# Sixty-three transposes of the identity in TensorE's three gaps ahead of the feed-forward net, in an eight-core transformer block

## The chip, the cores and the metric

The kernel runs on the 8 cores of one Trainium2 chip (two dies of four cores). Each core computes 256 of the 2048 query tokens; the cores exchange nothing. The metric is the device time of the slowest core in microseconds, lower is better. Beside it stands the profile of one execution, whose own time was taken as well.

## The reference

One transformer block in float32, with 16 heads of 64, on x of (2048, 256) and a context of (1601, 192):

```python
x = _attn(_ln(x, g1, b1), _ln(x, g1, b1), Wq1, Wk1, Wv1, Wo1, bo1) + x
x = _attn(_ln(x, g2, b2), context, Wq2, Wk2, Wv2, Wo2, bo2) + x
x = _geglu_ff(_ln(x, g3, b3), Wp, bp, Wf, bf) + x
```

`_attn` projects q, k and v, takes softmax(q k^T / 8) v in each head and projects the result with Wo. `_geglu_ff` computes h = x Wp + bp (2048 columns), splits it in a and gate, and returns (a * gelu(gate)) Wf + bf.

## The kernel before

Each core works through 16 units: unit u is a pair of heads, units 0 to 7 of the self-attention, 8 to 15 of the attention over the context. A unit goes over its keys in tiles of 128 (16 tiles, or 13 for the context). For a tile TensorE multiplies keys with queries (`scores`, L744 and L750, with operands split in a high and a low part), ScalarE takes the exponential (L956), TensorE multiplies with the values (L764), and GpSimd adds up the probabilities (L717). Between these, an order written out by hand (`PLACES`, `BETWEEN`) places jobs for the next unit: keys, queries, row maxima, values. Every engine runs its own list in that order and waits on semaphores.

What matters here is the end, where nothing is left to put between. After the last tile of unit 15 the list `BETWEEN["end"]` gives TensorE three jobs, `sum y ln.2`, which `work_job` (L787) issues:

- **sum** (L860): the products of the probabilities' sums with a block of ones, 8 matmuls, shown as 16 records, since each of these float32 matmuls leaves two records in the trace. VectorE then takes the reciprocal (L1163) and normalises the output (L1166).
- **y** (L868): the output projection of the last pair of heads, 2 matmuls in 4 records. VectorE adds it to the residual (L1172), takes mean and variance (L1073, L1076), ScalarE the root (L941), VectorE the reciprocal (L1080) and the normalised rows (L1083).
- **ln 2** (L874): 4 transposes of the normalised rows, one record each. ScalarE scales them into `ctx_hi` (L1029), then into `xq_t` (L1033), and VectorE subtracts the two into `ctx_lo` (L1135).

Then comes the feed-forward net. For each of 8 blocks f of 128 hidden columns TensorE computes gate and up (L930): 12 matmuls of 128x256, one record each, of which two in each half need `ctx_lo`; the others need only `ctx_hi`. ScalarE takes the GELU (L1060), VectorE multiplies and splits the result (L1215, L1092, L1094), and TensorE multiplies the hidden block with Wf (L911, 6 matmuls) two blocks later. The gate of block f >= 2 waits for the hidden block f-2 (`hidden_done`). The first gate is written into `max_banks[0]`, a PSUM bank that the row maxima used until unit 14 and that nothing uses between.

TensorE's queue is in order: what is issued ahead of y, ln or the first gate is done ahead of it.

Of the kernel before, what the change touches and what calls it, by code (L numbers as in the profile page):

```python
# [11 lines left out]
P = 128  # L12
# [22 lines left out]
UNITS = 2 * PAIRS  # L35
# [401 lines left out]
def xattn_block(nc, x, ctx, cols, bias, wqk, wv, wo, wp, wf, out):  # L437
# [5 lines left out]
    with stack:  # L443
        def sb(name, shape, dtype=FP32, within=stack):
            return within.enter_context(nc.sbuf_tensor(name, shape, dtype))
# [32 lines left out]
        ident = sb("ident", [P, P])  # L478
# [50 lines left out]
        def psum(name):  # L529
            return stack.enter_context(nc.psum_tensor(name, [P, BANK], FP32))  # L530

        score_banks = [psum(f"scores{n}") for n in range(2)]
        max_banks = [psum(f"max_scores{n}") for n in range(3)]
# [63 lines left out]
        def work_of(job):  # L597
            return work_banks[bank_of[job]]
# [14 lines left out]
        def _(sp):  # L613
# [25 lines left out]
            for step in STEPS:  # L639
                for job in step.jobs:  # L640
                    if job[0] == "k":
                        _, T, j = job
                        start, width = LAYERS[layer_of(T)].key_chunks[j]
                        sp.wait_ge(hi_ready, COUNTS.split[job] + 1)
# [36 lines left out]
        def _(pool):  # L681
# [11 lines left out]
            for step in STEPS:  # L693
                for job in step.jobs:
                    if job[0] == "split":
                        _, g, c = job
                        k = DIM_TILES * g + c

                        pool.wait_ge(xn_hi_ready, k + 1)
                        cut = slice(g * BANK, (g + 1) * BANK)  # L700
                        nc.gpsimd.tensor_tensor(xn_lo[:, c, cut], probs[:, k % RING, :],
                                                xn_hi[:, c, cut].bitcast(FP32), ALU.subtract).then_inc(xn_lo_ready, 1)
                if step.tile is None:
                    continue
                u, t = step.tile
                if not 0 < t < added_tiles(u):
                    continue
                g = tile_number(u, t)
                rows = LAYERS[layer_of(u)].tile_keys[t]
                acc = sums[0:rows, u % 2, :]  # L710
                if t == 1 and u >= 2:

                    pool.wait_ge(work_ready, number["sum", u - 2] + 1)
                if t > 1:
                    pool.wait_ge(sums_added, adds_through(u, t - 1))
                pool.wait_ge(probs_ready, g + 1)
                nc.gpsimd.tensor_tensor(acc, probs[0:rows, (g - 1) % RING, :] if t == 1 else acc,  # L717
                                        probs[0:rows, g % RING, :], ALU.add).then_inc(sums_added, 1)

        @block.tensor  # L720
        def _(pe):
# [48 lines left out]
            def max_pair(job):  # L770
# [6 lines left out]
                for a in range(2):  # L777
                    n = COUNTS.max_number[job] + a
                    if n >= 3:
# [2 lines left out]
                                     k_both[T % 2][a][:, start:start + width],  # L782
                                     start=True, stop=True).then_inc(max_ready, 1)

            def work_job(job, unit_tiles):
                kind, work = job[0], work_of(job)

                if uses[job] > 1:
                    pe.wait_ge(taken(job), uses[job] - 1)
# [2 lines left out]
                if kind == "turn":  # L792
                    _, g, c = job
# [12 lines left out]
                elif kind == "k":  # L806
                    _, T, j = job
# [12 lines left out]
                elif kind == "v":  # L820
                    _, Q, n = job
# [59 lines left out]
            for step in STEPS:  # L881
                if step.tile is not None:
                    scores(*step.tile)
                    tiles += 1
                for job in step.jobs:
                    if job[0] == "max":
                        max_pair(job)
                    elif job[0] in WORK:
                        work_job(job, tiles)
                    elif job[0] == "pv":  # L890
                        for tile in behind:
                            weighted_values(*tile)
                        behind = []
                if step.copy_out is not None:
                    for tile in behind:
                        weighted_values(*tile)
                    behind = []
                if step.tile is not None:
                    behind.append(step.tile)


            pe.wait_ge(ff_weights_ready, FF_PIECES)
            pe.wait_ge(ff_input_hi, 1)
            pe.wait_ge(out_copied, UNITS)
# [34 lines left out]
        def _(act):  # L939
# [19 lines left out]
            def job_part(job):  # L959
# [28 lines left out]
                act.wait_ge(work_ready, number[job] + 1)  # L988
                if kind == "turn":
                    _, g, c = job  # L990
                    k = DIM_TILES * g + c
                    if k == 0:
# [283 lines left out]
```

## Time and profile before

| | us |
|---|---|
| median of 3 runs | 568.79 |
| lowest and highest | 567.87, 568.84 |
| the profiled execution's own time | 567.39 |
| its span, on its slowest core (core 4) | 565.1 |
| spans of the 8 cores | 562.8 to 565.1 |
| TensorE busy on that core | 529.2 (94%) |

The span runs from a core's first instruction to its last. The program is 94% TensorE. TensorE has two clock levels here, 1.2 and 2.4 GHz; the profile gives the share that was granted, 1.00 for 2.4 GHz and 0.50 for 1.2 GHz. Before the first change of level that was recorded the profile shows 1.00, whatever the level was; there the duration of the instructions has to be read. A matmul's end is modelled, and the next may start before it: in a row of several, the duration covers the first start to the last end.

### The profile page before, as it was taken

How to read it: one execution, taken by the hardware profiler on the slowest of the kernel's cores; microseconds unless marked ns; L12 is line 12 of the kernel's file. 1: busy time of each engine (PE TensorE's matmuls, PEld its weight loads, DVE VectorE, ACT ScalarE, POOL GpSimd, SP SyncE). 2: the span in 40 equal slices, each digit the busy share in tenths (PEclk: the TensorE clock that was granted, in tenths of full speed). 3: DMA queues.
4: the chain of work that ended last, by engine and by line, in shares of the span. 5: the costliest groups of instructions: out<-in, count | busy, mean ns of one | idle time of the engine just before them, and what ended most of it. 6: DMA issues, size and time to landing. Idle time of an engine off the chain costs nothing.

```text
span 565.1 us, 9649 instructions; the slowest of 8 cores (562.8 to 565.1 us)
## 1 busy us (share of the span) xinstructions
PE 529.2 (94%) x3550; PEld 420.7 (74%) x3550; DVE 375.4 (66%) x659; ACT 301.3 (53%) x574; POOL 291.4 (52%) x228
## 2 busy tenths in 40 slices
PE   0599999999999999999999999999999999999778
PEld 0478877877877778787777977787878787776467
DVE  3886566657666574765847376578868677788844
ACT  1455547465473645646455447565564646566531
POOL 5150573746637465464877003756657475578500
PEclk9999999999999999999999999999999999999969
DMA  8522302113030130302211022031211272110000
GB/s 211 165 57 57 75 20 57 38 48 76 2 78 25 50 74 11 94 2 70 53 36 35 0 66 60 29 77 25 64 37 50 73 239 69 25 45 11 1 1 20
DMA packets 21052, 31.40 MB, mean 56 GB/s; under 512 B 3085, under 2 KB 13454, under 8 KB 20750
## 3 DMA queue, kind: packets, MB, share of 16 engines
q1 hardware_dynamic: 21006, 30.79, 21.2%
q8 instruction: 29, 0.48, 0.4%
q14 instruction: 17, 0.14, 0.1%
HBM read 15.53 MB, written 0.26 MB: 28 GB/s over the span
## 4 chain that ended last, share of the span: by engine, by line
PE 87%; DVE 7%; ACT 2%; DMA 2%; issue 1%; SPq 0%; DVEq 0%; ACTq 0%
PE attn_out L764 19%; PE work L818 12%; PE scores L744 11%; PE work L831 11%; PE max_scores L781 9%; PE scores L750 9%; DVE part_max L1107 3%; PE work L868 2%; PE work L842 2%; PE scores L831 2%; PE max_scores L930 2%; DMA v_sb<-x 2%; PE work L860 1%; PE scores L911 1%; DVE stats L1073 1%
## 5 line engine op out<-in xcount | busy, mean ns | idle before, releaser
L717 POOL TENSOR_TENSOR sums<-sums,probs 128x512 f32<-128x512 f32 (+1 forms) x194 | 252.6, 1302 | 111.6 <-ACT probs L956 104.0
L956 ACT ACTIVATE probs<-scores 128x512 f32<-128x512 f32 (+1 forms) x232 | 136.9, 598 | 118.0 <-PE scores L750 98.7
L1107 DVE TENSOR_REDUCE part_max<-max_scores 128x1 f32<-128x512 f32 (+2 forms) x256 | 146.7, 626 | 41.5 <-PE max_scores L781 40.3
L744 PE MATMUL scores<-q_hi,k_both 128*128 128x256 f32 (+1 forms) x464 | 132.4, 308 | 0.7 <-ACT probs L956 0.7
L750 PE MATMUL scores<-q_lo,k_one 65*128 65x256 f32 (+1 forms) x464 | 120.9, 283 | 0.3 <-DMA q_lo<-max_rows 0.2
L1158 DVE TENSOR_TENSOR k_both<-work,k_both 64x512 fp32r<-64x512 f32 (+2 forms) x122 | 76.6, 628 | 63.2 <-ACT k_both L1009 61.6
L744 PEld LDWEIGHTS scores<-q_hi,k_both 128*128 128x128 f32 (+1 forms) x464 | 86.9, 187 | 30.9 <-issue 23.5
L764 PE MATMUL attn_out<-probs,v_sb 128*64 128x256 f32 x824 | 106.5, 388 | 0.0
L750 PEld LDWEIGHTS scores<-q_lo,k_one 65*128 65x128 f32 (+1 forms) x464 | 87.3, 188 | 3.1 <-issue 0.7
L781 PE MATMUL max_scores<-k_both,q_hi 128*128 128x512 f32 (+2 forms) x256 | 80.9, 391 | 2.2 <-DVE part_max L1107 0.8
L1009 ACT CAST k_both<-work 64x512 fp32r<-64x512 f32 (+2 forms) x122 | 64.8, 531 | 31.2 <-PE work L818 29.6
L764 PEld LDWEIGHTS attn_out<-probs,v_sb 128*64 128x64 f32 x824 | 52.7, 136 | 33.9 <-issue 7.6
L717 POOL TENSOR_TENSOR sums<-probs 128x512 f32<-128x512 f32 x16 | 20.6, 1287 | 109.0 <-ACT probs L956 90.4
L781 PEld LDWEIGHTS max_scores<-k_both,q_hi 128*128 128x128 f32 x256 | 42.5, 189 | 14.8 <-DVE part_max L1107 8.0
L831 PE MATMUL work<-w_v_parts,xn_hi 128*128 128x256 f32 x232 | 41.8, 282 | 0.0
L1021 ACT COPY v_sb<-work 128x512 f32<-128x512 f32 (+1 forms) x44 | 25.4, 581 | 30.5 <-PE work L831 30.3
L818 PE MATMUL work<-xn_hi,w_k 128*128 128x512 f32 x116 | 37.6, 405 | 0.0
L831 PEld LDWEIGHTS work<-w_v_parts,xn_hi 128*128 128x128 f32 x232 | 34.7, 189 | 1.7 <-issue 0.4
L1163 DVE RECIPROCAL sum_recip<-work 128x256 f32<-128x256 f32 x14 | 24.5, 1749 | 2.5 <-PE work L860 2.5
L1172 DVE TENSOR_TENSOR x_own<-x_own,work 128x512 f32<-128x512 f32 x14 | 9.6, 686 | 23.2 <-PE work L868 23.2
L818 PEld LDWEIGHTS work<-xn_hi,w_k 128*128 128x128 f32 x116 | 21.1, 189 | 4.0
L831 PE MATMUL work<-w_v_parts,xn_lo 128*128 128x256 f32 x116 | 23.3, 282 | 0.0
(144 smaller groups left out, 664.9 us busy)
## 6 DMA issues: line engine op xcount, KB each, us to landing
k_one<-k_both SPq DMA_DIRECT2D x64, 128.0 KB, 2.3
k_one<-k_both SPq DMA_DIRECT2D x48, 100.0 KB, 2.2
w_qk<-wqk SPq DMA_DIRECT2D x16, 256.0 KB, 2.8
v_sb<-x SPq DMA_DIRECT2D x4, 512.0 KB, 9.8
w_v<-wv SPq DMA_DIRECT2D x8, 256.0 KB, 2.6
w_o<-wo SPq DMA_DIRECT2D x16, 128.0 KB, 2.0
v_sb<-wp SPq DMA_DIRECT2D x1, 2048.0 KB, 10.3
k_one<-k_both SPq DMA_DIRECT2D x16, 100.5 KB, 2.2
```

The source lines that it names most:

```text
L717: nc.gpsimd.tensor_tensor(acc, probs[0:rows, (g - 1) % RING, :] if t == 1 else acc, probs[0:rows, g % RING, :], ALU.add).then_inc(sums_add ...
L744: nc.tensor.matmul(dst, k_both[b][a][:, cut], q_hi[b][a][:, :], start=True, stop=False)
L750: last = nc.tensor.matmul(dst, k_one[b][a][:, cut], q_lo[b][:, a, :], start=False, stop=True)
L764: last = nc.tensor.matmul(out_bank[a * HALF:(a + 1) * HALF, 0:QUERIES], values_of(Q)[0:m, t, col:col + HALF], probs[0:m, g % RING, a * QUE ...
L781: nc.tensor.matmul(max_banks[n % 3][:, 0:width], q_hi[T % 2][a][:, i * P:(i + 1) * P], k_both[T % 2][a][:, start:start + width], start=Tru ...
L818: last = nc.tensor.matmul(work[:, 0:width], w_k[0:rows, part, :], src[0:rows, start:start + width], start=(n == 0), stop=(n == len(terms) ...
L831: last = nc.tensor.matmul(work[0:m, (t % 2) * QUARTER:(t % 2 + 1) * QUARTER], src[0:rows, t * P:t * P + m], w_v_parts[Q % 2][0:rows, part, :],
L956: nc.scalar.activation(probs[0:m, g % RING, :], score_banks[g % 2][0:m, :], ACT.Exp, scale=SCALE).then_inc(probs_ready, 1)
L1009: last = nc.scalar.copy(k_both[T % 2][a][rows, start:start + width], work[rows, 0:width])
L1021: nc.scalar.copy(values_of(Q)[0:m, 2 * n:2 * n + tiles, :], work[0:m, 0:tiles * QUARTER].rearrange("p (t n) -> p t n", n=QUARTER)).then_in ...
L1107: nc.vector.tensor_reduce(part_max[:, a * Q_TILES + i, j:j + 1], max_banks[n % 3][:, 0:width], AX.X, ALU.max).then_inc(max_taken, 1)
L1158: last = nc.vector.tensor_tensor(lo, work_of(job)[rows, 0:width], hi.bitcast(FP32), ALU.subtract)
```

## The change

A helper `keep_clock(n)` issues n transposes of the 128x128 identity `ident` (float32), against `ident` itself, into the first 128 columns of `max_banks[0]`. They wait for nothing and signal nothing, and nobody reads what they write. It is called three times on TensorE's queue: with 22 ahead of y of the last unit, with 29 ahead of ln 2, and with 12 ahead of the first wait of the feed-forward net.

```diff
+            def keep_clock(transposes):
+                for _ in range(transposes):
+                    nc.tensor.transpose(max_banks[0][:, 0:P], ident[:, :], ident[:, :])
+
             def work_job(job, unit_tiles):
                 kind, work = job[0], work_of(job)
+                if job == ("y", UNITS - 1):
+                    keep_clock(22)
+                elif job == ("ln", 2):
+                    keep_clock(29)
 
                 if uses[job] > 1:
                     pe.wait_ge(taken(job), uses[job] - 1)
...
+            keep_clock(12)
             pe.wait_ge(ff_weights_ready, FF_PIECES)
             pe.wait_ge(ff_input_hi, 1)
             pe.wait_ge(out_copied, UNITS)
```

No other instruction moves. On TensorE, behind the last product with the values, the order was this (here x2 counts matmuls of the program; a line is an operation, its output and its inputs):

```order
L860 MATMUL scores<-sums,ones 64x256 x2
L868 MATMUL scores<-w_o,o_norm 128x256 x2
L874 MATMUL work<-ident,probs 128x128 x4
L930 MATMUL max_scores<-ctx_hi,xn_hi 128x256 x2
L930 MATMUL max_scores<-ctx_hi,xn_lo 128x256 x2
L930 MATMUL max_scores<-ctx_lo,xn_hi 128x256 x2
```

And in the changed kernel, at the same place (lines below the insertion have moved by 10 or 11):

```order
L870 MATMUL scores<-sums,ones 64x256 x2
L789 MATMUL max_scores<-ident 128x128 x22
L878 MATMUL scores<-w_o,o_norm 128x256 x2
L789 MATMUL max_scores<-ident 128x128 x29
L884 MATMUL work<-ident,probs 128x128 x4
L789 MATMUL max_scores<-ident 128x128 x12
L941 MATMUL max_scores<-ctx_hi,xn_hi 128x256 x2
L941 MATMUL max_scores<-ctx_hi,xn_lo 128x256 x2
```

Each batch stands ahead of the job that waits, so it fills TensorE's time only if it is through when the wait ends.

## Rows read from the trace of the kernel before

**Rows 1.** The page: granted TensorE clock in 40 slices of the span, in tenths
```profile
PEclk9999999999999999999999999999999999999969
```
**Rows 2.** Spans and mean granted clock of two cores
```profile
core 0: 565.0 us, clock 0.988
core 4: 565.1 us, clock 0.991
```
**Rows 3.** Chain of waits, core 4, 530 to 549 us: start, duration, what, records
```profile
530.91 1.76 PE scores L860 x16
...
532.69 1.77 DVE sum_recip L1163
...
535.16 1.11 PE scores L868 x4
...
539.51 1.10 PE work L874 x4
...
540.63 1.02 ACT ctx_hi L1029 x2
...
542.60 0.70 DVE ctx_lo L1135
...
543.34 3.35 PE max_scores L930 x14
...
547.90 1.43 PE max_scores L930 x12
```
**Rows 4.** Busy time by stretch, core 4: PE, PEld, DVE, ACT, POOL, then granted clock
```profile
526.00:534.00 8.00, 6.18 (x50) 3.95 (x49) 7.22 (x7) 6.62 (x11) 4.61 (x3) 1.00 0.00 0
...
534.00:538.00 4.00, 1.10 (x4) 0.68 (x4) 2.53 (x7) 0.13 (x1) 0.00 (x0) 0.93 0.01 2
538.00:542.00 4.00, 1.33 (x5) 0.99 (x6) 1.59 (x4) 1.66 (x5) 0.00 (x0) 0.50 0.00 0
...
548.00:560.00 12.00, 12.00 (x104) 12.00 (x103) 7.16 (x18) 2.84 (x6) 0.00 (x0) 1.00 0.01 1
```
**Rows 5.** Timeline, core 0, TensorE: y and ln at the end
```profile
533.81 1.93 PE L868 MATMUL scores<-w_o,o_norm 128*128 128x256 f32 x4 [2.52 <-DVE o_norm L1166]
538.99 1.09 PE L874 MATMUL work<-ident,probs 128*128 128x128 f32 x4 [3.24 <-DVE probs L1083]
```
**Rows 6.** Timeline, core 4, TensorE: ln 1, ln 2 and the first gate
```profile
319.66 0.60 PE L874 MATMUL scores<-ident,probs 128*128 128x128 f32 x4
...
539.51 1.09 PE L874 MATMUL work<-ident,probs 128*128 128x128 f32 x4 [3.24 <-DVE probs L1083]
...
541.75 0.76 PE L930 MATMUL max_scores<-ctx_hi,xn_hi 128*128 128x256 f32 x2 [1.16 <-issue]
```
**Rows 7.** Timeline, core 4, ScalarE and VectorE: first block of the feed-forward net
```profile
542.58 1.28 ACT L1060 ACT_TABLE_LOAD   x1
...
544.17 0.47 ACT L1060 ACTIVATE probs<-max_scores,vec_cols 128x256 f32<-128x256 f32 x1 [0.31 <-PE max_scores L930]
...
545.52 0.48 DVE L1215 SCALAR_TENSOR_TENSOR probs<-max_scores,vec_cols,probs 128x256 f32<-128x256 f32 x1 [2.23 <-PE max_scores L930]
...
546.37 0.42 DVE L1094 TENSOR_TENSOR hidden_lo<-probs,hidden_hi 128x256 fp32r<-128x256 f32 x1
```
**Rows 8.** Timeline, core 4, TensorE near the start
```profile
21.36 2.04 PE L842 MATMUL scores<-xq_t,w_qk 128*128 128x256 f32 x4 [1.62 <-DVE xn_hi L1188]
...
24.49 1.08 PE L796 MATMUL work<-ident,v_sb 128*128 128x128 f32 x4 [0.23 <-DVE v_sb L1083]
25.23 0.81 PE L818 MATMUL scores<-xn_hi,w_k 128*128 128x512 f32 x2
```
**Rows 9.** The same on core 6
```profile
18.64 2.04 PE L842 MATMUL scores<-xq_t,w_qk 128*128 128x256 f32 x4 [1.61 <-DVE xn_hi L1188]
...
22.51 1.20 PE L818 MATMUL scores<-xn_hi,w_k 128*128 128x512 f32 x2
...
24.36 0.73 PE L818 MATMUL scores<-xn_hi,w_k 128*128 128x512 f32 x2
```

## The prediction

> **What bounds the kernel now.** I read the granted clock first, since the change adds work and removes none: it can only pay through the clock. The page shows full clock in every slice but one near the end, at 0.6 [rows 1]. The chain of waits around that slice shows that TensorE hands the lead away three times: after the last sums VectorE leads from 532.69 until y starts at 535.16; after y, which ends at 536.27, VectorE and ScalarE lead until ln at 539.51; after ln, ending at 540.61, ScalarE leads until the first gate matmul at 541.75 [rows 3, 6]. One more wait follows, for `ctx_lo`, until 543.34. From there TensorE alone is the chain. The reader is to see two things. TensorE is idle in the gaps, so work there that fits is free. And TensorE's clock is at 1.00 up to 534, at 0.50 from 538 to 542 with TensorE 1.33 of 4.00 us busy, and at 1.00 again from 548 [rows 4], so the first feed-forward matmuls, which lead, run at half speed: 20 of them take from 543.34 to 547.90, 4.56 us, and the next 12 take 1.43 us, 0.119 each [rows 3].
>
> The stretch at half clock differs between cores. From the mean clock, core 4 lost (1 - 0.991) x 565.1 = 5.1 us of clock, so 10.2 us at half; core 0 lost 6.8, so 13.6 us at half [rows 2]. On core 0 the clock had fallen by y: its four records took 1.93 us where core 4 took 1.11 [rows 3, 5].
>
> **The cost of a transpose.** The same float32 128x128 transpose, at full clock: four took 0.60 us with a modelled last record of 0.27, so (0.60 - 0.27) / 3 = 0.11 from start to start; at half clock 1.09 with 0.43 for the last, 0.22 [rows 6]. The nearest rows are the very instruction with other data, so I take 0.109 at full and 0.213 at half (both inside the rounding of these).
>
> **Does each batch fit?** A record is modelled 0.16 longer than the spacing, so a gap holds 0.16 more than it shows.
> - Ahead of y: 532.67 to 535.16 is 2.49, with 0.16 2.65; 22 x 0.109 = 2.40. Fits with 0.25 to spare.
> - Ahead of ln: 536.27 to 539.51 is 3.24, with 0.16 3.40; 29 x 0.109 = 3.16. Fits with 0.24.
> - Ahead of the gate: 540.61 to 541.75 is 1.14, with 0.16 1.30; 12 x 0.109 = 1.31. It just fits. Late by 0.01 it costs nothing: the four first gate matmuls at full clock take 4 x 0.119 = 0.48, then TensorE waits for `ctx_lo` anyway, 1.1 us at full clock.
>
> So at full clock the cost of 63 transposes is nothing, covered by VectorE's and ScalarE's chain. The 126 instructions more (each transpose has a weight load) have to be fetched as well. No row shows a fetch that TensorE waited for; the bounds are 0 and the 1.16 us of idle put down to "issue" ahead of the first gate, were all of it a fetch [rows 6]. I take 0, as pairs at 0.119 us pass without a pause a few us later [rows 3]. Their writes go to a bank that is read by no one then; VectorE and ScalarE read other banks. No DMA, SP or POOL work is touched.
>
> **What the clock gives back, core 4.** If TensorE is kept at full clock:
> - y: already at full clock on core 4, 0. On core 0: 1.93 - 1.11 = 0.82.
> - ln: 1.09 becomes 0.60, so 0.49, and everything behind it starts that much earlier. The gate's first four matmuls are not on the path (`ctx_lo` is, and it depends on ScalarE).
> - the 20 matmuls from `ctx_lo` on: 20 x 0.119 = 2.38, plus about 0.2 for the restart after the wait and the last record's end, 2.6. Instead of 4.56, so 1.96.
> - a new wait, and who is late next: block 2's gate waits for hidden block 0. Start of the `ctx_lo` matmuls: 543.34 - 0.49 = 542.85. The GELU table load ends at 543.86 - 0.49 = 543.37, GELU to 543.85, up is ready after 8 matmuls and 0.16 at 543.96, and the multiply, cast and subtraction take from 545.52 to 546.79, 1.27 us [rows 7]: done at 545.22 plus a little. TensorE comes to it at 542.85 + 20 x 0.119 + 0.1 = 545.3. So 0 to 0.1 lost. Later blocks give VectorE 18 x 0.119 = 2.1 us for 1.27 us of work.
>
> Sum: 0.49 + 1.96 - 0.05 = **2.4 us on core 4**. On core 0 it is 0.82 + 0.49 and some 2.1, 3.4, so core 4 stays the slowest. Against the profiled execution's own time: 567.39 - 2.4 = 565.0. The median of the runs is 1.40 above that execution. Part of it can be the longer stretch: had core 4 drawn the one of core 0, it would have been 1.0 later, and this 1.0 goes as well. So the changed kernel's median lies between 565.0 + 0.4 = 565.4 and 568.8 - 2.4 = 566.4. I take 565.8, with 564.9 to 566.6 for this case.
>
> **Does a transpose hold the clock?** This is the question on which all hangs. Near the start the clock is low at first. On core 4 four matmul records (L842) run 21.36 to about 23.2, then eight transposes and nothing else up to 25.23, the last four still at half speed (1.08); the next pair takes 0.81 instead of 1.2, so the clock rose inside it [rows 8]. So it rose with about 0.2 us of matmuls behind two us of transposes. On core 6 the same matmuls ended at 20.5 and the clock had not risen at 22.51 (1.20 for the pair), nor for nearly two us of matmuls more, until about 24.5 [rows 9]. If only L842 and L818 counted, core 4 rose on far less than what left core 6 low; if the transposes count, the two are alike. These had real data, the new ones the identity; no row shows whether that matters.
>
> The Trainium skill says the contrary: "TensorE: Matmul & The Clock Gate", Part 4 on the PE-mode transpose, has it that full clock does not engage for transposes, as they do not count as busy in the same way. By that rule the time would be rival A's; the rows near the start speak against it.
>
> **Rivals.**
> - **A, slower: the clock falls although the transposes run.** Place: the batch ahead of ln. On core 4 the clock falls as now, 0.93 of 534 to 538 [rows 4], which is 3.4 us at 1.00 and then 0.50, so at 537.4. The batch starts at 536.27 - 0.16 = 536.11; 12 of the 29 are done by 537.4, 17 take 17 x 0.213 = 3.6, until 541.05: ln is 1.5 late. Then 4 x 0.213, then 12 x 0.213 = 2.6 instead of 1.3, and the gate's four at half: 0.5 more than `ctx_lo` needs. 2.0 late. On core 0, where all 29 run at half: 6.2 us against a room of 3.25 and some 0.2 [rows 5], 2.7 late, and 3.2 with the third batch. Some comes back, since with a later start fewer feed-forward matmuls fall before the clock rises: half of the delay at most. So 1.0 to 3.2 slower; I say 571.0. It decides at 3.40 / 29 = 0.117 us a transpose: above it ln is late. For: the page. Against: rows 8 and 9. Chance 0.09.
> - **B, no change: the clock holds through ln, then falls in the feed-forward net's first wait**, 1.1 us at full clock ahead of `ctx_lo`, which nothing fills. Only ln's 0.49 stays (and y's on cores such as 0): 568.2. Against: TensorE would be busy on both sides of that wait, and 526 to 534, with 6.18 of 8.00 busy, held the clock [rows 4]. Chance 0.07.
> - **C, faster by less: the batches overrun at full clock**, because loading the identity and streaming it do not overlap as well in 29 in a row. Place: y and ln. At 0.14 us each: 22 x 0.14 = 3.1 against 2.65, 29 x 0.14 = 4.1 against 3.40, 1.1 late in all, the third batch hidden. Gain 1.3: 567.3. Against: four in a row show 0.11 [rows 6]. Chance 0.08.
> - That the change does not do what it says: the order of instructions shows the three batches in place, so I give this nothing of its own.
>
> **How the numbers follow.** A measurement of this kernel can tell about 0.2% (1.1 us) from no change. The likeliest case, 0.76, gives 565.8. Faster by more than 0.2%: that case and most of C, 0.83. Within 0.2%: B and the rest of C, 0.08. Slower: A, 0.09. The range runs from 564.7 (the likeliest case with the whole 3.4 us on the slowest core and a little below) to 567.5, which takes in C; A, B and the tails stay out, under 0.2.
>
> **What would show it.** Granted clock 1.00 on all cores from 530 to 560; 22, 29 and 12 records spaced 0.11; gaps ahead of y and ln with TensorE idle for 0.2 to 0.3 only, y and ln not later than before relative to VectorE's work; ln in 0.60; the first 12 matmuls of the net after `ctx_lo` at 0.12; cores' spans shorter by 1.8 to 3.5, more on those with the longer stretch before. Wrong: any 0.50 between 530 and 548, transposes at 0.21, ln waiting for TensorE's queue.

## The result, and the profile after

| | before | changed |
|---|---|---|
| median, us | 567.76 (6 runs) | 565.8 (6 runs) |
| lowest and highest | 567.32, 568.84 | 565.43, 566.1 |
| the profiled execution's own time | 567.39 | 566.1 |
| its slowest core and span | core 4, 565.1 | core 2, 563.9 |

The ratio is 0.9961, with a 95% interval of 0.9948 to 0.9974: faster by 2.2 us, 1.5 to 3.0 (the two medians differ by 1.96). Three more runs of the kernel before had moved its median from 568.79 to 567.76. Taken again in three later comparisons, the changed kernel gave 0.9950 (0.9936 to 0.9965), 0.9957 (0.9944 to 0.9969) and 0.9956 (0.9944 to 0.9969), so 2.4 to 2.8 us. In some executions of either kernel the cores of one die run at a lower clock and the time is some per cent longer; the times, medians and ratios in this document leave such executions out.

The page of the changed kernel shows 63 TensorE records more (3613), and the low slice near the end [rows 1] is gone. Another, of 0.8, stands near the start:

```profile
PE 535.0 (95%) x3613; PEld 426.9 (76%) x3613; DVE 375.5 (67%) x659; ACT 301.5 (53%) x574; POOL 291.3 (52%) x228
...
PEclk9989999999999999999999999999999999999999
```

The spans and mean granted clocks of the cores, to set against [rows 2]:

```profile
core 0: 563.4 us, clock 0.997
...
core 2: 563.9 us, clock 0.997
...
core 4: 561.3 us, clock 0.999
```

Core 4, the slowest before, is now among the fastest: 565.1 became 561.3. That is 3.8 us, but its last reciprocal, which lies ahead of the changed part, came at 530.96 and not at 532.69 (shown below), so 1.7 of them are not the change's. Cores 0 and 2 are the longest, and the only ones below 0.999.

**The tail.** The timeline of TensorE on core 4 through the gaps, to set against [rows 3, 6]:

```profile
530.85 2.62 PE L789 MATMUL max_scores<-ident 128*128 128x128 f32 x22
533.44 1.10 PE L878 MATMUL scores<-w_o,o_norm 128*128 128x256 f32 x4
534.38 3.33 PE L789 MATMUL max_scores<-ident 128*128 128x128 f32 x29
537.79 0.63 PE L884 MATMUL work<-ident,probs 128*128 128x128 f32 x4
538.26 1.47 PE L789 MATMUL max_scores<-ident 128*128 128x128 f32 x12
...
541.17 0.51 PE L941 MATMUL max_scores<-ctx_lo,xn_hi 128*128 128x256 f32 x2 [0.88 <-DVE ctx_lo L1146]
...
543.43 0.40 PE L941 MATMUL attn_out<-ctx_lo,xn_hi 128*128 128x256 f32 x2
543.83 0.50 PE L941 MATMUL max_scores<-ctx_hi,xn_hi 128*128 128x256 f32 x2
544.17 0.40 PE L941 MATMUL max_scores<-ctx_hi,xn_lo 128*128 128x256 f32 x2
...
558.23 0.28 PE L922 MATMUL scores<-w_f_lo,hidden_hi 128*128 128x256 f32 x1
```

29 transposes in 3.33 us with 0.27 for the last are (3.33 - 0.27) / 28 = 0.109 each. The 22 are (2.62 - 0.27) / 21 = 0.112 apart. ln takes 0.63 us where it took 1.09. The wait for `ctx_lo` is there with 0.88 shown as idle, and the stretch by engines gives full clock throughout:

```profile
534.00:550.00 16.00, 15.03 (x124) 14.25 (x123) 8.95 (x23) 5.88 (x11) 0.00 (x0) 1.00 0.01 2
```

VectorE on core 4, the last reciprocal and the first hidden block:

```profile
530.96 1.76 DVE L1174 RECIPROCAL sum_recip<-scores 128x256 f32<-128x256 f32 x1 [0.78 <-PE scores L870]
532.76 0.42 DVE L1177 TENSOR_TENSOR o_norm<-o_raw,sum_recip 128x256 f32<-128x256 f32 x1
...
542.50 0.49 DVE L1226 SCALAR_TENSOR_TENSOR probs<-max_scores,vec_cols,probs 128x256 f32<-128x256 f32 x1 [1.39 <-PE max_scores L941]
...
543.35 0.43 DVE L1105 TENSOR_TENSOR hidden_lo<-probs,hidden_hi 128x256 fp32r<-128x256 f32 x1
```

That reciprocal is the mark by which cores and kernels can be compared, since nothing of the change lies ahead of the sums that it waits for. y starts 533.44 - 530.96 = 2.48 us behind it, and did so before at 535.16 - 532.69 = 2.47 [rows 3]: the first batch made nothing late. The start of ln follows y by 4.35 us in both. So the batches were free.

The chain of waits does not say that. On the same core:

```profile
529.18 1.73 PE scores L870 x16
530.92 2.55 PE max_scores L789 x22
533.47 1.07 PE scores L878 x4
534.54 3.17 PE max_scores L789 x29
537.71 0.08 issue
537.79 0.65 PE work L884 x4
```

It goes through the transposes, as if y and ln had waited for them. Against that stands VectorE's `o_norm`, which set y's start before:

```profile
534.48 0.43 DVE o_norm L1166
```

Before, it ended at 534.91 and y started 0.25 us later; now it ends at 532.76 + 0.42 = 533.18, and y starts 0.26 us later. The last transpose starts at 530.85 + 2.62 - 0.27 = 533.20, and its modelled end, 533.47, lies behind y's start, so its end is not what y waited for. Where two engines finish that close together, the chain can name the wrong one; the distance from a common mark tells.

From the reciprocal's start to the last matmul's start ("the tail's work" below) there were 562.04 - 532.69 = 29.35 us on core 4 and there are now 558.23 - 530.96 = 27.27. For all cores, from the same two marks of each timeline, in us:

| kernel | core 0 | 1 | 2 | 3 | 4 | 5 | 6 | 7 |
|---|---|---|---|---|---|---|---|---|
| before | 30.37 | 28.80 | 30.17 | 29.35 | 29.35 | 28.89 | 30.34 | 29.17 |
| changed | 27.24 | 27.26 | 27.25 | 27.25 | 27.27 | 27.24 | 27.25 | 27.25 |

A spread of 1.6 us has gone to 0.03, with 1.5 to 3.1 us on each core, 2.3 in the mean. Behind the last matmul come 0.8 us of VectorE and 2.3 to 2.7 us until the output is stored, in either kernel.

**The head.** What makes a core slow now is ahead. Core 2, timeline of TensorE near the start:

```profile
25.75 0.63 PE L828 MATMUL scores<-xn_hi,w_k 128*128 128x512 f32 x2
28.41 1.12 PE L806 MATMUL scores<-ident,v_sb 128*128 128x128 f32 x4 [2.04 <-DVE q_lo L1169]
```

The busy time of the engines around it, with a granted clock of 0.86:

```profile
22.00:34.00 12.00, 9.50 (x38) 7.41 (x38) 8.75 (x23) 7.96 (x14) 4.47 (x4) 0.86 0.10 22
```

The clock had risen, and after an idle stretch of 2.04 us it was down again: four transposes take 1.12 us. This happened on cores 0 and 2 in this execution, whose last reciprocals came at 533.05 and 533.53, against 530.89 to 532.36 on the others. Core 1 idled longer in the same gap and kept its clock:

```profile
27.19 0.66 PE L806 MATMUL scores<-ident,v_sb 128*128 128x128 f32 x4 [2.52 <-DVE q_lo L1169]
```

Nothing in the change touches that place. The fall there is only a part of what makes a core slow. In the 22 executions of the changed kernel, 33 of 176 cores have a mean clock of 0.997, which is what one such fall leaves; their spans are 563.0 us in the mean, those of the others 561.9, and the slowest core is one of them in 13 of the 22. What else spreads the heads is not shown.

### The profile page after: what moved, and what is told of

Same layout as the page of the kernel before. It is cut to its first block, busy times and chain, and to the rows that moved or that the text cites. A ratio compares the mean times of both kernels' runs of the same rounds, so it can differ in the third digit from the quotient of the medians.

```text
span 563.9 us, 9775 instructions; the slowest of 8 cores (561.3 to 563.9 us)
## 1 busy us (share of the span) xinstructions
PE 535.0 (95%) x3613; PEld 426.9 (76%) x3613; DVE 375.5 (67%) x659; ACT 301.5 (53%) x574; POOL 291.3 (52%) x228
## 4 chain that ended last, share of the span: by engine, by line
PE 87%; DVE 6%; DMA 3%; ACT 2%; issue 1%; SPq 0%; DVEq 0%; ACTq 0%
PE attn_out L764 19%; PE work L828 12%; PE scores L744 11%; PE work L841 11%; PE max_scores L781 10%; PE scores L750 9%; DVE part_max L1118 3%; PE work L878 2%; DMA v_sb<-x 2%; PE work L852 2%; PE scores L841 2%; PE max_scores L941 2%; PE work L870 1%; PE max_scores L789 1%; PE scores L922 1%; ACT q_hi L1025 1%
## 5 line engine op out<-in xcount | busy, mean ns | idle before, releaser
L1032 ACT COPY v_sb<-work 128x512 f32<-128x512 f32 (+1 forms) x44 | 25.4, 581 | 30.5 <-PE work L841 30.3
```

The source lines that it names most:

```text
L1032: nc.scalar.copy(values_of(Q)[0:m, 2 * n:2 * n + tiles, :], work[0:m, 0:tiles * QUARTER].rearrange("p (t n) -> p t n", n=QUARTER)).then_in ...
```

## The experiments

**The change again.** Its kernel unchanged, in three of the comparisons.

> The changed kernel once more, to size the gain and to have it beside the next runs on one chip. The tail is the stretch from the start of VectorE's last reciprocal of the sums (1.76 us long) to the core's last instruction; before the change it was 31.9 to 33.8 us on the 8 cores, after it 30.35 to 30.46 on all. Theory (the tail's spread was the clock alone, and what is left of a core's spread comes from the head): tails again 30.3 to 30.5 on all 8 cores, the slowest core is the one whose head was longest, ratio to before 0.994 to 0.998. Rival (the even tails were luck of this one execution): some core shows a clock of 0.5 in the tail and a tail over 31.

Measured: 565.4 us (564.98 to 566.52), ratio 0.9950. The tail's work is 27.24 to 27.25 us on all 8 cores. The tails to the last instruction are 30.34 to 30.65, one (core 6) above the 30.5 I gave: its output took 2.62 us to be stored, against 2.31 to 2.40. Core 3, with the latest reciprocal (532.97), is the slowest (563.3). The theory holds. Core 3 shows no fall in its head; only core 7 fell there, and its reciprocal came at 531.84.

> The changed kernel a third time, as the measure for the two kernels with work in the head's gaps that run beside it. Theory (the tail is now even, the slowest core is made by its head): tails 30.3 to 30.5 on all cores, spans differ by 1 to 3 us, the longest span is the core with the latest last reciprocal; ratio to before 0.994 to 0.997. Rival (tails spread again): some tail over 31.

> The changed kernel again, as the measure for the warm head beside it: ratio to before 0.994 to 0.997, tails 30.3 to 30.5.

Measured: 565.18 and 565.5 us, ratios 0.9957 and 0.9956; tail's work 27.2 to 27.3 us on all 16 cores. The tails to the end reach 30.76, again by the store, 2.3 to 2.7 us. Over the executions that the last comparison uses, the mean of all cores' spans is 564.2 before (9) and 562.2 changed (5), the mean of the slowest 565.7 and 563.2.

**One batch out.** Three kernels, each without one call:

```diff
-                if job == ("y", UNITS - 1):
-                    keep_clock(22)
```
```diff
-                elif job == ("ln", 2):
-                    keep_clock(29)
```
```diff
-            keep_clock(12)
```

> Only 29 and 12 transposes; the gap of 2.9 us ahead of y stays idle. Theory (each gap alone can bring the clock down, depending on when it falls on a core): on some cores, 2 to 4 of 8, the clock falls about y as it did on cores 0, 2 and 6 before; there the 29 transposes run partly at 0.21 instead of 0.11 us, so ln is late and the tail is 31.5 to 34; the other cores keep 30.4. Rival (the first batch is idle work, ln's batch alone holds the clock): all tails 30.4.

> Only 22 and 12 transposes; the gap of 3.6 us ahead of ln stays idle. Theory (the clock falls for want of work in the longest gap): most cores fall to half speed between y and the net, tails 31 to 33 on most cores, and the 12 transposes at half speed cost nothing beside. Rival (22 and 12 with y between them are enough): all tails 30.4.

> Only 22 and 29 transposes; the gap of 1.4 us ahead of the first gate stays idle, followed by four matmuls and the wait of 1.2 us for ctx_lo. Theory (TensorE then works only 0.5 us in some 3 us, less than what let the clock fall on every core before): at least one core of 8 falls to half speed in the net's first blocks, with a tail over 31. Rival (the ln transposes and the net's start are enough, so the third batch is not needed): all tails 30.3 to 30.5.

Measured, the tail's work in us:

| left out | core 0 | 1 | 2 | 3 | 4 | 5 | 6 | 7 | cores with 0.5 in the tail |
|---|---|---|---|---|---|---|---|---|---|
| first, 22 | 28.7 | 28.7 | 28.4 | 28.7 | 27.3 | 27.2 | 28.7 | 28.5 | 6 |
| second, 29 | 28.6 | 27.7 | 27.7 | 28.7 | 27.7 | 27.6 | 27.6 | 27.7 | 8 |
| third, 12 | 27.3 | 28.5 | 27.3 | 28.5 | 28.5 | 27.2 | 27.2 | 28.6 | 4 |

None of the three rivals holds: each gap alone lets the clock fall on some cores. Without the first batch it was 6 cores where I had 2 to 4, with tails of 31.5 to 32.1 to the end; the other two kept the clock over 2.52 us of idle. Without the second batch all eight fell, but the tails are 30.8 to 31.8, over 31 on three cores, where I had 31 to 33 on most. Without the first batch the second works against the kernel. Core 1, TensorE:

```profile
535.13 1.10 PE L876 MATMUL scores<-w_o,o_norm 128*128 128x256 f32 x4 [2.52 <-DVE o_norm L1175]
536.07 5.00 PE L789 MATMUL max_scores<-ident 128*128 128x128 f32 x29
```

The 29 take 5.00 us and not 3.33; ln starts at 540.90, 5.77 us behind y, so 1.42 late. y still took 1.10 us here, so the clock was full at y and was lost within the batch. So a batch costs where the clock falls in spite of it, ahead of it or inside it. Without the second batch, core 0 shows the same for the third, 12 in 2.77 us in place of 1.47:

```profile
538.22 1.09 PE L882 MATMUL work<-ident,probs 128*128 128x128 f32 x4 [3.25 <-DVE probs L1092]
539.10 2.77 PE L789 MATMUL max_scores<-ident 128*128 128x128 f32 x12
...
542.52 0.63 PE L939 MATMUL max_scores<-ctx_lo,xn_hi 128*128 128x256 f32 x2
```

The `ctx_lo` matmuls come 542.52 - 538.22 = 4.30 us behind ln; with no batch, at half clock, it was 543.34 - 539.51 = 3.83 [rows 3]. So these 12 did cost 0.47, which I had put at nothing in this expectation (and at 0.5 in rival A). Without the third batch, core 1 falls to half speed within the first two `ctx_lo` matmuls and is back at full speed at 544.48:

```profile
540.72 0.66 PE L940 MATMUL max_scores<-ctx_lo,xn_hi 128*128 128x256 f32 x2 [0.88 <-DVE ctx_lo L1145]
...
544.48 0.40 PE L940 MATMUL attn_out<-ctx_lo,xn_hi 128*128 128x256 f32 x2
```

The times themselves were 567.0, 566.5 and 565.68 us, from one execution each. The counts of cores rest on these too, so they say that a fall happens, not how often.

**Half of each batch.** 11, 14 and 6.

```diff
-                    keep_clock(22)
+                    keep_clock(11)
...
-                    keep_clock(29)
+                    keep_clock(14)
...
-            keep_clock(12)
+            keep_clock(6)
```

> 11, 14 and 6 transposes in place of 22, 29 and 12: each gap is filled to a half. Theory (how much of a gap is filled decides): on some cores the clock still falls between y and the net, tails 31 to 32 there, 30.4 on the others. Rival (any work in each gap is enough, as no gap then reaches 2 us): all tails 30.3 to 30.5.

Measured: 565.46 us in one execution; the tail's work is 27.24 to 27.25 us on all 8 cores, and no core shows 0.5 in the tail. The theory falls and the rival stands: the gaps need not be full. Core 4 idled 1.17 and 1.72 us ahead of y and ln and was at full clock behind both:

```profile
535.38 1.10 PE L878 MATMUL scores<-w_o,o_norm 128*128 128x256 f32 x4 [1.17 <-DVE o_norm L1177]
536.32 1.69 PE L789 MATMUL max_scores<-ident 128*128 128x128 f32 x14
539.73 0.63 PE L884 MATMUL work<-ident,probs 128*128 128x128 f32 x4 [1.72 <-DVE probs L1094]
```

It is one execution of 8 cores, so how often a core falls with 31 transposes is not known.

**Twice each batch.** 44, 58 and 24.

> 44, 58 and 24 transposes, twice as many as in the change, to price a batch that overruns its gap. Theory (0.109 us each, room of 2.65, 3.40 and 1.30 us, the third overrun mostly hidden by the wait for ctx_lo): y late by 2.1, ln by 2.9, the net by 0.2, so the tail is 35.5 us on all cores, 5.2 more than 30.35. Rival (at twice the length the transposes go slower or faster than 0.109, for want of instructions or of weights): tail under 35 or over 36.

Measured: 571.07 us, and 32.41 to 32.44 us of tail's work on all cores, 5.18 more than with the change; to the end 35.5 to 35.9, the 0.4 again the store. Core 3:

```profile
531.92 5.03 PE L789 MATMUL max_scores<-ident 128*128 128x128 f32 x44
536.78 1.03 PE L878 MATMUL scores<-w_o,o_norm 128*128 128x256 f32 x4
537.65 6.50 PE L789 MATMUL max_scores<-ident 128*128 128x128 f32 x58
543.98 0.60 PE L884 MATMUL work<-ident,probs 128*128 128x128 f32 x4
```

(6.50 - 0.27) / 57 = 0.109. Against 2.48 and 4.35 us, y comes 2.26 us late on core 3 and ln 2.85 more, so 0.07 is left for the net, where I had 2.1, 2.9 and 0.2: the first gap has 0.1 less room than worked out, and the sum of 5.2 hides it. The price of a transpose is confirmed, and with it that a batch costs nothing up to its room and 0.109 us apiece beyond. Rival C, slower transposes in a long row, is out.

**Work in the wait for `ctx_lo`.** 8 transposes into `max_banks[1]`, behind the gate's first four matmuls.

```diff
                         if f == 0 and src is ctx_lo:
+                            if done is gate_ready and c == 0:
+                                for _ in range(8):
+                                    nc.tensor.transpose(max_banks[1][:, 0:P], ident[:, :], ident[:, :])
                             pe.wait_ge(ff_input_lo, 1)
```

> The change, and 8 transposes more, into another idle bank, in the net's wait of 1.16 us for ctx_lo. Theory (the clock holds through that wait as it is, and the wait ends with VectorE): tails 30.3 to 30.5, as without them. Rival (the restart after the wait costs, 0.34 us for the first two matmuls in place of 0.24, and work right ahead of it saves it; or the batch overruns): tail shorter by 0.1, or longer by 0.1 to 0.3.

Measured: 565.41 us in one execution, tail's work 27.25 to 27.34 us. Nothing gained or lost to within 0.1 us, and on core 4 the first two matmuls behind the wait still took 0.34 us (542.00 to 542.34); the tails to the end, 30.35 to 30.81, differ by the store alone.

**The head.** Here `("turn", g, c)` is the job with the four transposes of half c of token group g, and `("q", 0)` the one of the first queries. The first kernel fills the gap in which cores 0 and 2 lost the clock; the second warms TensorE from the start as well; the third does so with longer batches in the second and third gap.

```diff
+                if job == ("turn", 2, 1):
+                    keep_clock(16)
```
```diff
+                if job == ("turn", 0, 0):
+                    keep_clock(76)
+                elif job in (("turn", 1, 0), ("q", 0)):
+                    keep_clock(14)
+                elif job == ("turn", 2, 1):
+                    keep_clock(16)
```
```diff
+                if job == ("turn", 0, 0):
+                    keep_clock(76)
+                elif job == ("turn", 1, 0):
+                    keep_clock(26)
+                elif job == ("q", 0):
+                    keep_clock(18)
+                elif job == ("turn", 2, 1):
+                    keep_clock(16)
```

> The change, and 16 transposes more in the gap of 2.1 us near 27 to 29 us, ahead of the transposes of the third token group, where the clock fell on cores 0 and 2 of the changed kernel. Theory (that fall makes these cores the slowest): no core at 0.5 between 27 and 33 us, the slowest core shorter by 0.5 to 1 us, ratio to before 0.992 to 0.995, against 0.995 to 0.996 for the change alone. Rival (the head's end is set by VectorE, or other gaps bring the clock down as well): same as the change, within 0.3 us.

> The same with 76 transposes ahead of the first token transposes (TensorE idles there for 12.6 to 14.6 us), 14 ahead of the second token group and 14 ahead of the first queries, so that TensorE is at full clock from about 8 us on and not from 22 to 27. Theory (the four query matmuls and the transposes near the start lie on the chain at half clock, some 1 us): the last reciprocal comes 0.5 to 1.5 us earlier than in the kernel with the one head gap filled, ratio to before 0.990 to 0.994. Rival (76 transposes at half clock run past the first token group's normalisation on early cores, and 14 at half clock past the gaps): last reciprocal later, ratio 0.995 or more.

> The kernel with the warm head, with 26 and 18 transposes in its second and third gap in place of 14 and 14, as the clock fell there at 17 to 18 us on the three cores whose second load of x came late. Theory: the clock holds on all cores from 7 us on, the longest span falls from 562.9 to 561.5 or so; ratio to before 0.991 to 0.994. Rival (the late load itself sets these cores' head, or the longer batches overrun the gaps on early cores): longest span 562.5 or more, ratio 0.994 to 0.996 as before.

Measured:

| kernel | median, us | ratio to before, 95% interval | spans in the profile |
|---|---|---|---|
| change, beside the first two | 565.18 | 0.9957, 0.9944 to 0.9969 | 560.5 to 563.8 |
| one head gap filled | 565.02 | 0.9949, 0.9937 to 0.9962 | 560.8 to 562.8 |
| warm head, 14 and 14 | 565.06 | 0.9949, 0.9936 to 0.9961 | 559.6 to 562.9 |
| change, beside the last | 565.5 | 0.9956, 0.9944 to 0.9969 | 560.5 to 563.0 |
| warm head, 26 and 18 | 563.64 | 0.9930, 0.9913 to 0.9948 | 560.2 to 561.4 |

With one gap filled no core fell after its first rise, as expected, but the intervals of 0.9949 and 0.9957 overlap: whether that alone makes the kernel faster stays open. The first warm head missed its 0.990 to 0.994: its last reciprocals came 0.9 us earlier in the mean (530.55 after 531.44), as expected, but not on the slowest cores. Five cores came in at 559.6 to 560.8, and three at 561.8 to 562.9, which had lost the clock again at 17 to 18 us. Core 5:

```profile
14.10 1.69 PE L789 MATMUL max_scores<-ident 128*128 128x128 f32 x14
18.92 1.12 PE L812 MATMUL scores<-ident,v_sb 128*128 128x128 f32 x4 [3.12 <-DVE v_sb L1100]
19.82 2.59 PE L789 MATMUL max_scores<-ident 128*128 128x128 f32 x14
```

There the second token group came late, TensorE idled 3.12 us, and the next 14 ran at half speed into the start of the queries' matmuls: the fall that the batches were to prevent, and on top of it the overrun that the rival names. With 26 and 18 no core falls after its first rise, at 4.6 to 7.4 us. Core 7, the slowest:

```profile
1.54 10.02 PE L789 MATMUL max_scores<-ident 128*128 128x128 f32 x76 [1.54 <-POOL ident L684]
13.32 1.09 PE L814 MATMUL work<-ident,v_sb 128*128 128x128 f32 x8 [1.77 <-DVE v_sb L1102]
14.25 3.00 PE L789 MATMUL max_scores<-ident 128*128 128x128 f32 x26
17.75 0.66 PE L814 MATMUL scores<-ident,v_sb 128*128 128x128 f32 x4 [0.49 <-DVE v_sb L1102]
18.24 2.13 PE L789 MATMUL max_scores<-ident 128*128 128x128 f32 x18
20.48 1.10 PE L860 MATMUL scores<-xq_t,w_qk 128*128 128x256 f32 x4
```

The queries' four records take 1.10 us, where they took 2.04 [rows 8, 9]. In one of its three other executions, though, core 6 has a mean clock of 0.997 and is the slowest (562.4), so these batches do not exclude a fall. This version beats both kernels: 4.0 us less than before by its ratio (3.0 to 4.9), and about 1.5 less than the change beside it. The intervals of these two ratios just touch, but its four executions, 563.62 to 564.65 us, all lie below the five of the change, 565.17 to 565.65. Over the executions that the comparison uses, the slowest span is 561.7 in the mean (4 executions), against 563.2 (5) and 565.7 (9), 1.5 us below the change.

## Why the prediction was right, and where it was not

The time, 565.8, and the direction came out as forecast; the gain did not quite. I had 3.0 us against the median then shown, and it is 2.2 (1.5 to 3.0), with later comparisons at 2.4 to 2.8.

- **Transposes hold the clock**: right. In the eight profiled executions with the three whole batches (64 cores) no core shows 0.5 between the last reciprocal and the last matmul, and each batch left out brings it back. The rule of the Trainium skill, "TensorE: Matmul & The Clock Gate", Part 4, by which full clock does not engage for transposes, is contradicted here, most plainly by the warm head: from 1.54 us on there are only transposes of the identity, and the first eight transposes of real data behind them take 1.09 us, at full speed, where four took about as much at half [rows 6]. The page gives it beside figures for bf16; what the runs here contradict it with are float32 transposes. Rival A is out as a forecast; its price is real, as the kernel without the first batch shows (29 in 5.00 us).
- **The ground for that step**: it did not carry it. I compared core 4, which rose behind four matmuls, eight transposes and some 0.2 us of matmuls, with core 6 [rows 8, 9], and called the two alike if transposes count. But core 6 had the same eight transposes between:

```profile
20.48 1.06 PE L796 MATMUL work<-ident,v_sb 128*128 128x128 f32 x4
21.77 1.09 PE L796 MATMUL work<-ident,v_sb 128*128 128x128 f32 x4 [0.23 <-DVE v_sb L1083]
```

At 22.7 it had done what core 4 had done when it rose, and it stayed at half speed for nearly 2 us more. Like work left one core low and not the other, so these rows said nothing on whether transposes count. That the step held is, as far as this ground goes, luck; the batches left out and the warm head are what shows it.
- **The batches fit**: right, with y at 2.48 and ln at 4.35 us as before. Ahead of ln 0.24 us was to spare, as worked out; ahead of y it was 533.44 - 533.20 - 0.11 = 0.13 and not 0.25. Doubled, they cost 5.18 us where 5.2 was worked out.
- **ln**: 0.49 forecast, 0.46 measured (1.09 to 0.63).
- **The net at full clock**: 1.96 forecast. Before, block 2 followed the 20 matmuls without a wait (core 4):

```profile
547.74 0.39 PE L930 MATMUL max_scores<-ctx_hi,xn_hi 128*128 128x256 f32 x2
```

From start to start the 20 took 547.74 - 543.34 = 4.40 us. Now the last pair starts at 543.43, and two records later, at 543.67, block 2 could have started: 543.67 - 541.17 = 2.50. That is 1.90.
- **The new wait**: this step failed in size. I gave 0 to 0.1 us and took 0.05; it cost 0.26. Hidden block 0 was finished at 543.35 + 0.43 = 543.78, 2.61 us behind the first `ctx_lo` matmul and not 2.4: 0.11 of that is the slower first pair (0.35 us for 0.24), which I had left out of its chain, and 0.10 lies between the end of up's last record (542.40) and VectorE's start. TensorE began block 2 at 543.83, 0.16 later than it could have, and block 2's first pair took 0.34 us in place of 0.24, another 0.10. From the first `ctx_lo` matmul to the last matmul core 4 gained 18.70 - 17.06 = 1.64 us, which is 1.90 - 0.26, where the terms gave 1.91. The whole on core 4 was 2.08 instead of 2.4.
- **Core 4 stays the slowest**: wrong. The slowest core of the changed kernel is the one whose head was longest, cores 2 and 0 here. I had looked for the differences between cores in the tail only; the head differs by 2.6 us between them (last reciprocals at 530.89 to 533.53), and its clock falls on some cores, which explains a part of it. The slowest core is the greatest of eight sums of head and tail, and the tail's 1.5 to 3.1 us count only as far as they meet a long head.
- **From the profiled execution to the median**: my 1.40 us between them was mostly a median of three runs that lay high; of six it is 0.37. That 565.8 was met, and that the median lay within 565.4 to 566.4, is luck in so far as two misses cancel: a smaller sum on a lower baseline, 567.76 - 2.1 = 565.7. And that sum is core 4's, while the time is now that of another core.
- **Rival B**, a fall in the wait for `ctx_lo`: it did not occur with the three batches, and occurred on 4 of 8 cores once the third was out. So it was a real danger, and the third batch is what kept it away.

## What to carry to other kernels

Where TensorE waits some microseconds for a chain of small operations and then leads again, look at the granted clock behind the gap: in-order work without waits, ahead of the waiting job, costs nothing up to the gap's room and can buy the next stage's full speed. Size it by the record spacing at full clock and leave slack, since a batch that does not keep the clock runs at half speed and overruns; here half of each batch did as well as the whole, in the one execution that there is. On several cores, compare stages from a common mark on each core before naming the slowest: once one stage is even, the next one's spread sets the time.

## What the runs showed of the hardware that I had not expected

- The same code ran 27.24 to 27.35 us from the last reciprocal to the last matmul on every core once the clock held, with the three batches whole or halved; all the 1.6 us of spread between cores before were clock.
- Near the start the clock fell around idle stretches as short as 1.81 us (core 6 of the last repeat of the change), and in the same gap it held on core 1 of the changed kernel over 2.52 us; ahead of y, with the first batch out, 2.52 us of idle let it fall on six cores and not on two. With 1.17 and 1.72 us of idle (half batches) it held on all eight. With the third batch out, idle of 1.16 and 0.88 us with four matmuls between let it fall on four cores of eight.
- Ahead of a core's first rise the profile writes a granted clock of 1.00, while transposes take 0.21 us each instead of 0.109; there the durations have to be read.
